# A mixture-of-experts layer's combine and LayerNorm, in one block, with the weighted sum as products on TensorE

## The edit

`combine` and `layer_norm` at the end are replaced by one block, `finish`. The normalised rows are no longer loaded: ScalarE makes them again from `X` with the mean and the reciprocal deviation that `route` left. The weighted sum of a tile is three products into one PSUM bank: the identity times the normalised rows, and two 128x128 diagonal matrices with the gates times the experts' rows. VectorE makes the diagonals of the first gate, ScalarE those of the second. There are 8 banks. Statistics, scales, normalisation, gamma and the last addition then go group by group, and VectorE measures and ScalarE normalises straight from PSUM.

```diff
@@ Routing.__init__
+        self.mean, self.rstd = m.sb("mean", [P, NT]), m.sb("rstd", [P, NT])
@@ Routing.build
-        mean, var, tmp, rstd = (m.sb(n, [P, NT]) for n in ("mean", "var", "tmp", "rstd"))
+        mean, rstd = self.mean, self.rstd
+        var, tmp = m.sb("var", [P, NT]), m.sb("tmp", [P, NT])
@@ new function, and its call in build
+def finish(nc, const, routing, rows, X, gamma, beta, out, cleared):
+    BANKS = 8
+    with ExitStack() as ctx:
+        m = Memory(nc, ctx, "last")
+        got = [m.sb(f"got{k}", [P, NT * D]) for k in range(2)]
+        share = [m.sb(f"share{k}", [P, NT * P]) for k in range(2)]
+        basis, Z = m.sb("basis", [P, NT * D]), m.sb("Z", [P, NT * D])
+        gamma_row, beta_row = m.sb("gamma_row", [P, D]), m.sb("beta_row", [P, D])
+        base_shift, stats = m.sb("base_shift", [P, NT]), m.sb("stats", [P, NT * 6])
+        mean, var, root, rstd, shift = (m.sb(n, [P, NT]) for n in ("mean", "var", "root", "rstd", "shift"))
+        p_s = [m.ps(f"p_s{k}", [P, 512]) for k in range(BANKS)]
+        affine_loaded, based, shared, added, summed = (
+            m.sem(n) for n in ("affine_loaded", "based", "shared", "added", "summed"))
+        loaded = [m.sem(f"loaded{g}") for g in range(NG)]
+        base_known, chain, var_ready, root_ready, shift_ready, normed, finished, stored = (
+            m.sem(n) for n in ("base_known", "chain", "var_ready", "root_ready", "shift_ready", "normed", "finished", "stored"))
+        shared_too = m.sem("shared_too")
+        block = ctx.enter_context(nc.Block())
+        def group(b, g):
+            return b[:, g * GT * D:(g + 1) * GT * D].rearrange("p (n d) -> p n d", d=D)
+        def tile(b, i):
+            return b[:, i * D:(i + 1) * D]
+        def total(i):
+            return p_s[i % BANKS][:, 0:D]
+        def load(eng, g, k):
+            first = k * NPAD + g * GT * P
+            eng.dma_start(group(got[k], g), rows[first:first + GT * P, :].rearrange("(i p) d -> p i d", p=P))\
+                .then_inc(loaded[g], 16)
+        @block.sync
+        def _(sp):
+            sp.wait_ge(cleared, 64)
+            load(sp, 0, 0)
+            sp.dma_start(beta_row[:, :], row(beta)).then_inc(affine_loaded, 16)
+            sp.dma_start(gamma_row[:, :], row(gamma)).then_inc(affine_loaded, 16)
+            for g in range(1, NG):
+                load(sp, g, 0)
+            for g in range(NG):
+                sp.wait_ge(finished, g + 1)
+                first, last = g * GT, min((g + 1) * GT, NT - 1)
+                sp.dma_start(out[first * P:last * P, :].rearrange("(i p) d -> p i d", p=P),
+                             Z[:, first * D:last * D].rearrange("p (i d) -> p i d", d=D)).then_inc(stored, 16)
+            sp.dma_start(out[(NT - 1) * P:N, :], Z[0:NTAIL, (NT - 1) * D:NT * D]).then_inc(stored, 16)
+            sp.wait_ge(stored, (NG + 1) * 16)
+        @block.gpsimd
+        def _(pool):
+            pool.wait_ge(affine_loaded, 32)
+            for g in range(NG):
+                x = group(X, g)
+                if g == 0:
+                    pool.wait_ge(based, GT)
+                else:
+                    pool.wait_ge(based, min((g + 1) * GT, NT))
+                pool.tensor_tensor(x, x, beta_row[:, :].unsqueeze(1).to_broadcast([P, GT, D]), ALU.add).then_inc(added, 1)
+        @block.scalar
+        def _(act):
+            def base(g):
+                for i in range(g * GT, (g + 1) * GT):
+                    act.activation(tile(basis, i), tile(X, i), ACT.Identity, scale=routing.rstd[:, i:i + 1],
+                                   bias=base_shift[:, i:i + 1]).then_inc(based, 1)
+            def shares(g):
+                for i in range(g * GT, (g + 1) * GT):
+                    act.activation(share[1][:, i * P:(i + 1) * P], const.ident[:, :], ACT.Copy,
+                                   scale=routing.gate[1][:, i:i + 1]).then_inc(shared_too, 1)
+            act.wait_ge(cleared, 64)
+            for g in range(NG):
+                load(act, g, 1)
+            act.wait_ge(base_known, 1)
+            for g in range(3):
+                base(g)
+                shares(g)
+            for g in range(NG):
+                act.wait_ge(var_ready, g + 1)
+                a, b = g * GT, (g + 1) * GT
+                act.activation(root[:, a:b], var[:, a:b], ACT.Sqrt).then_inc(root_ready, 1)
+                if g + 3 < NG:
+                    base(g + 3)
+                    shares(g + 3)
+                act.wait_ge(shift_ready, g + 1)
+                for i in range(a, b):
+                    act.activation(tile(Z, i), total(i), ACT.Identity, scale=rstd[:, i:i + 1],
+                                   bias=shift[:, i:i + 1]).then_inc(normed, 1)
+        @block.tensor
+        def _(pe):
+            def base(i):
+                pe.wait_ge(based, i + 1)
+                if i >= BANKS:
+                    pe.wait_ge(normed, i - BANKS + 1)
+                pe.matmul(total(i), const.ident[:, :], tile(basis, i), start=True, stop=False)
+            for i in range(BANKS):
+                base(i)
+            for i in range(NT):
+                pe.wait_ge(loaded[i // GT], 32)
+                pe.wait_ge(shared, i + 1)
+                pe.wait_ge(shared_too, i + 1)
+                pe.matmul(total(i), share[0][:, i * P:(i + 1) * P], tile(got[0], i), start=False, stop=False)
+                pe.matmul(total(i), share[1][:, i * P:(i + 1) * P], tile(got[1], i), start=False, stop=True).then_inc(summed, 1)
+                if BANKS <= i + GT - 1 < NT:
+                    base(i + GT - 1)
+        @block.vector
+        def _(dve):
+            c = Chain(dve, chain)
+            ts, tt, stt = dve.tensor_scalar, dve.tensor_tensor, dve.scalar_tensor_tensor
+            def scales(g):
+                a, b = g * GT, (g + 1) * GT
+                st = stats[:, :].rearrange("p (i s) -> p i s", s=6)[:, a:b, :]
+                mean_, var_, root_, rstd_, shift_ = (x[:, a:b] for x in (mean, var, root, rstd, shift))
+                c.settle()
+                c.did(tt(mean_, st[:, :, 1], st[:, :, 4], ALU.add))
+                c.did(tt(var_, st[:, :, 2], st[:, :, 5], ALU.add))
+                c.step(tt(root_, st[:, :, 1], st[:, :, 4], ALU.subtract))
+                c.did(ts(mean_, mean_, 0.5, None, ALU.mult))
+                c.step(stt(out=root_, in0=root_, scalar=0.25, in1=root_, op0=ALU.mult, op1=ALU.mult))
+                c.step(stt(out=var_, in0=var_, scalar=1.0 / D, in1=root_, op0=ALU.mult, op1=ALU.add))
+                ts(var_, var_, 1e-5, None, ALU.add).then_inc(var_ready, 1)
+                if g:
+                    weigh(g - 1)
+                dve.wait_ge(root_ready, g + 1)
+                c.step(dve.reciprocal(rstd_, root_))
+                refine(c, rstd_, var_, root_)
+                stt(out=shift_, in0=mean_, scalar=-1.0, in1=rstd_, op0=ALU.mult, op1=ALU.mult).then_inc(shift_ready, 1)
+            def weigh(g):
+                dve.wait_ge(normed, (g + 1) * GT)
+                z = group(Z, g)
+                c.step(tt(z, z, gamma_row[:, :].unsqueeze(1).to_broadcast([P, GT, D]), ALU.mult))
+                dve.wait_ge(added, g + 1)
+                tt(z, z, group(X, g), ALU.add).then_inc(finished, 1)
+            stt(out=base_shift[:, :], in0=routing.mean[:, :], scalar=-1.0, in1=routing.rstd[:, :], op0=ALU.mult,
+                op1=ALU.mult).then_inc(base_known, 1)
+            for i in range(NT):
+                ts(share[0][:, i * P:(i + 1) * P], const.ident[:, :], routing.gate[0][:, i:i + 1], None, ALU.mult).then_inc(shared, 1)
+            dve.wait_ge(affine_loaded, 32)
+            for g in range(NG):
+                for i in range(g * GT, (g + 1) * GT):
+                    dve.wait_ge(summed, i + 1)
+                    c.did(dve.bn_stats(stats[:, i * 6:(i + 1) * 6], total(i)))
+                scales(g)
+            weigh(NG - 1)
 def build(nc, a, out):
@@ -2808,9 +2966,7 @@
                 routing.route(nc, const, X, a["f1_router_b"], moe_in[1], row_stats,
                               behind=(down_parts, down_loaded))
                 relu_experts(nc, const, routing, moe_in[1], moe_out[1], up, up_loaded, a["f1_b1"], down, down_loaded, a["f1_b2"])
-            Y = Memory(nc, part, "last").sb("Y", [P, NT * D])
-            combine(nc, routing, moe_out[1], Y, unused_cleared, moe_in[1])
-            layer_norm(nc, "ln6", Y, X, a["f1_gamma"], a["f1_beta"], add=X, out=out)
+            finish(nc, const, routing, moe_out[1], X, a["f1_gamma"], a["f1_beta"], out, unused_cleared)
 def chunks(w):
```

## The program it belongs to

```python
def _layernorm(x, axis=-1, eps=1e-05):
    m = jnp.mean(x, axis=axis, keepdims=True)
    v = jnp.var(x, axis=axis, keepdims=True)
    return (x - m) / jnp.sqrt(v + eps)

def _L1_ffn_ref(x, gate_w, gate_b, w1, b1, w2, b2, gamma, beta):
    gate_logits = x @ gate_w + gate_b
    topk_vals, topk_idx = jax.lax.top_k(gate_logits, K)      # K = 2
    topk_w = jax.nn.softmax(topk_vals, axis=-1)
    h = jax.nn.relu(jnp.einsum('bsh,ehf->bsef', x, w1) + b1)
    expert_out = jnp.einsum('bsef,efh->bseh', h, w2) + b2
    sel = jnp.take_along_axis(expert_out, topk_idx[:, :, :, None], axis=2)
    moe = jnp.sum(topk_w[..., None] * sel, axis=2)
    y = x + moe
    mu = jnp.mean(y, axis=-1, keepdims=True)
    var = jnp.var(y, axis=-1, keepdims=True)
    return (y - mu) / jnp.sqrt(var + EPS) * gamma + beta

x = x + _L1_ffn_ref(_layernorm(x, axis=-1)[None], ...)[0]
```

## The kernel as it stood

| | before |
|---|---|
| time, median of 3 runs | 2428.32 us (2425.4 to 2429.73) |
| the profiled execution's own time | 2432.11 us |
| its span in the trace | 2430.4 us |
| TensorE / VectorE / ScalarE / GpSimd busy | 78% / 53% / 25% / 45% of the span |
| last instruction of the experts on VectorE, start | 2337.83 us |
| first load of `combine` issued | 2342.83 us |
| first weighted sum starts | 2362.49 us |
| statistics of the norm start | 2385.04 us |
| first normalised tile starts | 2405.01 us |
| last addition starts | 2420.93 us |
| last store issued | 2422.86 us |

### One profiled run, no edit

How to read it: one execution, slowest core, us unless ns; L and a number is a source line. 1 busy time by engine, 2 the same in 40 slices (tenths; PEclk the granted TensorE clock), 3 DMA queues, 4 the chain that set the end, 5 groups by cost and what they waited for, 6 DMA issues and landing times. The chain is left out here.

```text
span 2430.4 us, 34658 instructions
## 1 busy us (share of the span) xinstructions
PE 1886.5 (78%) x10340; PEld 1560.6 (64%) x10341; DVE 1276.6 (53%) x3060; ACT 599.6 (25%) x1310; POOL 1086.6 (45%) x1069
## 2 busy tenths in 40 slices
PE   7089788788675899999934969879999636899940
PEld 7056576566462799999932747658878533788830
DVE  5433398776565444444456546634443375233337
ACT  0412244333442111111101201122221231233312
POOL 0077677777521222222203757677765030444422
PEclk9999999999886899999977989989999866899975
DMA  5154555555328011111134423333332325221242
GB/s 199 62 143 136 142 142 147 141 146 142 108 86 323 26 33 33 33 34 34 33 112 164 120 83 110 111 112 105 109 103 85 117 96 236 83 65 59 64 138 94
DMA packets 179261, 261.80 MB, mean 108 GB/s; under 512 B 74177, under 2 KB 142621, under 8 KB 176724
## 3 DMA queue, kind: packets, MB, share of 16 engines
q0 software_dynamic: 49344, 131.89, 18.9%
q1 hardware_dynamic: 109580, 87.39, 11.4%
q10 hardware_dynamic: 20232, 41.30, 4.6%
HBM read 206.55 MB, written 56.86 MB: 108 GB/s over the span
## 5 line engine op out<-in xcount | busy, mean ns | idle before, releaser
L671 POOL DMA_INDIRECT agg_message<-table,edges_src x784 | 785.2, 1001 | 485.4 <-issue 227.1
L726 PE MATMUL agg_partial<-agg_message,agg_onehot 128*128 128x321 f32 (+1 forms) x1568 | 433.1, 431 | 92.1 <-DMA agg_message<-table,edges_src 65.2
L726 PEld LDWEIGHTS agg_partial<-agg_message,agg_onehot 128*128 128x128 f32 x1568 | 313.6, 203 | 200.5 <-issue 110.6
L2448 PEld LDWEIGHTS ex_p_h<-ex_xT,ex_own_up 128*128 128x128 f32 (+1 forms) x2464 | 280.6, 191 | 2.7 <-issue 1.4
L2448 PE MATMUL ex_p_h<-ex_xT,ex_own_up 128*128 128x128 f32 (+1 forms) x2464 | 281.3, 276 | 1.0 <-DVE ex_xT L2499 1.0
L2503 DVE COPY ex_own_up<-moe_up 128x1280 f32 x114 | 100.5, 882 | 168.0 <-PE ex_p_h L2448 167.2
L2407 POOL DMA_INDIRECT ex_x<-moe_in,route_token_at x58 | 57.4, 989 | 278.4 <-PE ex_p_x L2438 241.6
L736 ACT COPY agg_span<-agg_partial 128x321 f32<-128x321 f32 (+1 forms) x112 | 44.9, 401 | 417.7 <-PE agg_partial L729 408.7
L2573 POOL DMA_INDIRECT ex_x<-moe_in,route_token_at x66 | 64.4, 976 | 179.6 <-PE ex_p_x L2604 99.5
L702 DVE TENSOR_SCALAR agg_onehot<-edges_node,edges_rel,edges_weight 128x128 f32<-128x128 f32 x392 | 105.6, 356 | 69.2 <-PE agg_partial L729 69.2
L2617 PEld LDWEIGHTS ex_p_h<-ex_xT,ex_own_up 128*128 128x128 f32 x1024 | 119.4, 195 | 22.7 <-issue 21.3
(11 more groups left out here) (528 smaller groups left out, 3167.4 us busy)
## 6 DMA issues: line engine op xcount, KB each, us to landing
agg_message<-table,edges_src POOLq DMA_INDIRECT x784
agg_message<-in_edge_rows SPq DMA_DIRECT2D x56, 224.0 KB, 4.2
moe_up<-in_f_w ACTq DMA_DIRECT2D x8, 1386.0 KB
sums<-agg_span SPq DMA_DIRECT2D x56, 160.5 KB
moe_up<-in_f_w ACTq DMA_DIRECT2D x4, 2048.0 KB
moe_down<-in_f_w SPq DMA_DIRECT2D x4, 2048.0 KB
sums<-agg_span SPq DMA_DIRECT2D x56, 128.0 KB
comb_got<-moe_out SPq DMA_DIRECT2D x10, 640.0 KB, 7.6
```

Source lines behind the costliest of these rows:

```text
L671: pool.indirect_dma_start(out=to[:, k * w:k * w + D], out_offset=None, in_=self.table, in_offset=bass.IndirectOffsetOnAxis(ap=self.edges.s ...
L726: mm = pe.matmul(to, hot[:, k * P:(k + 1) * P], msg[:, k * w:(k + 1) * w], start=(k == 0), stop=(g == 0 and k == GE - 1))
L2448: return pe.matmul(to, own_up[:, o:o + n], xT[:, k * D + c * P:k * D + (c + 1) * P], start=(c == 0), stop=(c == 1))
```

## Forecast, written ahead of the run

No one engine bound the last 88 us before; afterwards TensorE's products and the round trip alternate. Start to 2371, three groups at 9.5 + 7 to 2421, end 2440 against 2422.4 before: 16 to 18 slower, 2444 us (2428 to 2460, 8 in 10).

## Measured

New time over old: 1.0062, so slower.

| | before | after |
|---|---|---|
| time, median | 2429.94 us (10 runs) | 2444.11 us (9 runs) |
| ratio after / before, 95% interval | | 1.0062 (1.0048 to 1.0075) |
| span of the profiled execution | 2430.4 us | 2441.1 us |
| start of the last stage in it (its first load is issued) | 2342.8 us | 2338.4 us |
| last stage, to the end of the span | 87.6 us | 102.7 us |

The kernel became slower by 14 us, 0.6%. The two profiled spans differ by only 10.7 us, because in this execution the stage happened to begin 4.4 us earlier (in the five traces of kernels with the new stage it begins between 2337.9 and 2345.9 us, although the code ahead of it is the same). So the stages are compared from their own starts: 102.7 less 87.6 is 15.1 us.

The account below looks back on a forecast made before the run.

Parts of the forecast that it names:

- a circle between TensorE and the other two: Last stage: TensorE begins tile 10's bank only after group 1's first tile is normalised; products and round trip alternate, 9.5 + 7 us.
- Which tile closes it: Last stage, PSUM banks: tile 10's bank was said to wait until group 1's first tile is normalised, and so on.
- The round trip of about 7 us: Between groups: last measurement, small steps, root, previous group's pair of 3.0 us, first tile on ScalarE; together about 7 us.
- The clock falls in each stand and comes back in each burst: TensorE, last stage: starts at 1.2 GHz, falls and rises with each 7 us gap; 9.5 us a group's products.
- the clock that stays full: Strongest rival: full clock and ScalarE's loads issued in 2 us; circle 13.5 us, 2423 us; faster overall had chance 0.14.
- the one that stays at half: Rival against the full clock: TensorE's clock may stay at half in the last stage, 2458 us; no separate chance given.
- ScalarE issues its loads first: Start of the last stage: ScalarE issues five loads before other work, about 7 us as SyncE did, to 2350.
- Group 0's products 8.5 us: Start of the last stage: after eight bases and a group of diagonals to 2356, TensorE's group 0 products take 8.5 us.
- Three circles of 16.5 us: Middle of the last stage: three groups, each 9.5 us of products plus 7 us of round trip, from 2371 to 2421.
- The end: Last group: products 7 us, then 9 to its first tile and through the others, 3 for the pair, to 2440.
- The gain that went: Last stage: removing the base load and VectorE's sum, and starting the norm with the first group, could save some 25 us.

## Looking back

### Why the prediction was right, and which terms were off

The prediction was 2444 us, slower by 16 to 18; measured were 2444.11 us, slower by 14 (ratio 1.0062, 1.0048 to 1.0075). The direction and the alternation of the engines came as said, but the exact hit is luck: the sum had the stage 17.6 us longer, and it got 15.1 us longer; the forecast then took the lower end of its 16 to 18, counted from 2428.3 us, and the kernel before measured 2429.94 over ten runs. Single terms missed by up to 4 us and cancelled. The last stage begins with its first load; instants below are counted from there.

- **Main cause: a circle between TensorE and the other two.** The prediction said that TensorE can't begin tile 10's bank before the first tile of group 1 is normalised, so that a group's products and the round trip through VectorE and ScalarE alternate. The alternation holds: TensorE stood 7.4, 8.7, 6.25 and 6.25 us between groups, VectorE and ScalarE stood in between. With two tiles of a group in a bank, and so room for the next group, the same products and the same work of the others took 2414.7 us, 14 us below the kernel before (ratio 0.9937), and the stage fell from 102.7 to 70.4 us. Up to 10 of these 32 us are the clock, which stayed at 1.00 there from 2360 to 2390.
- **Which tile closes it: wrong in the prediction.** Tile 10 shares its bank with tile 2, of group 0, and its base product was made before the stand. What waits for group 1's first tile, tile 5, is tile 13, and its base product stands ahead of tile 10's sum in TensorE's program. So 8 banks had room for three tiles of the next group, and the order of the program kept them from being multiplied. By the measured 0.43 or 0.86 us a product, their six products are an estimated 2.6 to 5.1 us of each stand. The run with two tiles in a bank changed the room and the order together; what the order alone costs is not shown.
- **The round trip of about 7 us, 3.0 of them the gamma and addition of the group before.** Measured 6.25 where nothing disturbs it, and 7.4 behind group 0, where ScalarE makes base rows instead. With that pair moved behind the shift the kernel took 2430.8 us, 11.5 us less in the stage: 7.6 from TensorE's stands, 2.1 from its bursts, the rest at the end.
- **The clock falls in each stand and comes back in each burst; 9.5 us a group.** Measured: bursts of 9.0, 8.7 and 9.7 us, product for product 0.85 us at first and 0.43 us later, with a granted clock of 0.50 and then 1.00, the two levels of 1.2 and 2.4 GHz. TensorE kept at work in its stands gave 7.6 us back (2436.2 us), so the clock is about half of the excess over before, but the stage stayed 7.5 us longer than before. Neither the clock that stays full (2423 us) nor the one that stays at half (2458 us) came. The Trainium skill, "TensorE: Matmul & The Clock Gate", section "What's actually happening", says that half rate is the idle default and that activity releases it; the trace agrees: behind a stand of 6.25 us a product's two records took 1.06 us, and later in the same burst 0.59 us.
- **ScalarE issues its loads first, about 7 us.** Measured 8.6 us. With all loads on SyncE the kernel took 2437.3 us, 6.2 us less in the stage. So the term was rightly in the sum, some 1.5 us too small.
- **Group 0's products 8.5 us: mis-sized.** They took 4.5 us (2354.25 to 2358.73 in the trace). The eight base products ahead of them ran without a break and at half clock for 6.5 us, and the clock had come back by their end. The start up to there took 15.8 us instead of 13.2, so the two errors cancelled for the most part, and TensorE began its next group's burst at 27.7 us where 28.2 was said.
- **Three circles of 16.5 us.** Measured 17.7, 14.9 and 16.0 us. The first is longer since a small step of VectorE took 2.63 us beside GpSimd's addition, which the sum left out; the other two have the shorter stand of 6.25 us, and the second also the shortest burst of the three.
- **The end.** The last group's products took 7.3 us for 7, the way from there to the last pair 8.0 for 9, and the pair 3.0 as said. The last addition was done 97.2 us after the start by the prediction and 94.6 by the trace, and in the kernel before after 79.6. That the excess came out as 15 instead of 17.6 is the sum of these.
- **The gain that went.** The prediction let up to 25 us go with the base load and VectorE's 21.5 us of sums. They went: the first measurement started 17.0 us after the stage's start instead of 42.2, and VectorE's busy time in the stage fell from 54.5 to 43.2 us. But from that measurement to the end the kernel before needed 45.4 us and this one 85.7: before, all sums were done by then; here four of the five groups' sums were still to come, each behind the round trip of the group before it.

### What to carry to other kernels

When a stage is cut into groups to overlap engines, count the buffers between them against the groups, and look at which instruction of the next group comes first in the program: with 8 banks and groups of 5 only three tiles of the next group fit, here an instruction for the fourth stood ahead of them, and the engines worked in turns instead of beside each other. A piece of work that nobody waits for should stand behind the value that closes the circle, not in front of it: moving one pair gave 11.5 us. Work moved to an idle TensorE in short bursts was priced at half clock for the first 4 to 6 us of each.

### What the runs showed of the hardware

- Beside GpSimd's addition of 2.88 us, one small step of VectorE on 128x5 values took 2.63 us, where the same line takes 0.17. Timelines of the kernel after, GpSimd's row and VectorE's:

```profile
2379.40 2.88 POOL L2792 TENSOR_TENSOR main_X<-main_X,last_beta_row 128x1280 f32<-128x1280 f32 x1 [12.39 <-ACT last_basis L2798]
```

```profile
2379.67 2.63 DVE L109 TENSOR_TENSOR last_root<-last_rstd 128x5 f32<-128x5 f32 x1
2382.34 0.17 DVE L110 TENSOR_TENSOR last_root<-last_root,last_var 128x5 f32<-128x5 f32 x1
```

  The step ends with the addition, at 2382.3. "GPSIMD Engine Reference" in the Trainium skill, section "Specifications", states that GpSimd shares its SBUF interfaces with VectorE, with contention where VectorE has two SBUF inputs; this step has two, and the trace agrees. Measurements out of PSUM kept their 0.43 us. The kernel before paid for this too: beside GpSimd's five additions three of its small steps on 128x25 values took 2.9, 2.9 and 2.8 us, the last of them with one input, where those behind took 0.17 to 0.19.
- Issuing held ScalarE long: five loads of 640 KB took 8.6, 9.1, 9.6 and 8.6 us in four kernels; in the first of these the fourth and fifth alone took 2.8 and 4.1 us. SyncE's first five in the kernel before took 7.0.
- The clock fell once inside a burst, after the stand was over. With the gamma and addition moved behind the shift, TensorE's timeline behind a stand of 3.70 us begins at 0.59 us for two records and goes to 1.02 and 1.06 a little later (granted clock 1.00 from 2389.7 to 2394.7, then 0.50 to 2398.0):

```profile
2393.35 0.67 PE L2831 MATMUL last_p_s<-last_basis,const_ident 128*128 128x256 f32 x2 [3.70 <-ACT last_Z L2822]
2393.86 0.59 PE L2839 MATMUL last_p_s<-last_got,last_share 128*128 128x256 f32 x2
...
2394.72 1.02 PE L2831 MATMUL last_p_s<-last_basis,const_ident 128*128 128x256 f32 x2
2395.53 1.06 PE L2839 MATMUL last_p_s<-last_got,last_share 128*128 128x256 f32 x2
```

  The next burst of the same kernel, behind another stand of 3.70 us, began at half clock (1.06 us for two records). Behind stands of 3.2, 2.3 and 1.1 us in the other runs bursts began at full clock, behind one of 3.5 us at half, and behind each of 6.25 us and more at half. So shortening the stands to 3.7 us did not save the half-clock part: the two bursts took 8.4 and 6.9 us instead of 9.7 and 7.3.
